# A fused decoder layer on one core: where the last batch's outer products and the last piece of the first tile plan stand

### What does this kernel compute?

```python
# attention (16 heads of 64)
sim  = einsum('bhid,bhjd->bhij', q, k) * SCALE          # causal mask, softmax
out  = (sigmoid(x @ Wg) * einsum('bhij,bhjd->bhid', attn, v)) @ Wout
# retention (16 heads of 8); q and k rotated by position
scores = einsum('bhsd,bhtd->bhst', q, k) * D            # D = gamma ** (s - t), s >= t
out    = einsum('bhst,bhtd->bhsd', scores, v)
# mixture of experts: 12 experts, 3 for each token
topw, sel = top_k(x @ Wg, 3);  cw = one_hot(sel) weighted by softmax(topw)
h = gelu(einsum('bsd,edh->ebsh', x, Wup) + bup)         # 128 -> 512
y = einsum('ebsh,ehd->ebsd', h, Wdown) + bdown          # 512 -> 128
# x = x + attention(norm(x)); x = x + retention(norm(x)); x = x + experts(norm(x))
```

### What was edited?

On GpSimd the two products of the last batch stood in a row between the second-last and the last `retained` of batch B-2. Now the first one stands behind the last send of batch B-3, and the second one behind `keep(B - 2)`. On DVE the third piece of the first plan moves from behind step 4 to behind step 5.

```diff
             retained(B - 2, 0)
             send(B - 3, 4)
-            for t in range(T):
-                products(t, kv_last).then_inc(p_kv, 1)
             retained(B - 2, 1)
             send(B - 3, 5)
+            products(0, kv_last).then_inc(p_kv, 1)
             keep(B - 2)
+            products(1, kv_last).then_inc(p_kv, 1)
             pack(B - 2)
...
                 step(b, b - 1, None, None, s, link)
-                if s < 5:
-                    early_plan(s - 2, link)
+                if s in (2, 3, 5):
+                    early_plan((2, 3, 5).index(s), link)
```

### What did one profiled run look like?

One profiled execution on the slowest core, in us unless ns is written; L12 is line 12 of the kernel. 1 busy time (PEld: TensorE's weight loads), 2 busy tenths in 40 slices (PEclk: granted clock), 3 DMA queues, 4 the chain that ended last, 5 costly groups with the idle time before them and its releaser, 6 DMA issues.

```text
span 533.7 us, 12663 instructions
## 1 busy us (share of the span) xinstructions
PE 476.1 (89%) x3683; PEld 392.7 (74%) x3683; DVE 398.3 (75%) x1359; ACT 340.0 (64%) x1012; POOL 265.8 (50%) x409
## 2 busy tenths in 40 slices
PE   2889999999999999999999999858886799999990
PEld 1767786776787677678687678536765799999990
DVE  4665477888887887888788888788799566555557
ACT  3558865866875776586586687526345577777760
POOL 3400014256267356545625636752575756666664
PEclk9989999999999999999999999978997999999997
DMA  8300000000000000000000000003754798887666
GB/s 274 94 2 1 1 1 2 2 18 18 5 15 15 10 2 24 13 0 25 10 5 15 20 5 16 16 25 101 226 177 146 205 255 252 233 225 231 200 170 160
DMA packets 58197, 42.88 MB, mean 80 GB/s; under 512 B 5059, under 2 KB 51447, under 8 KB 58160
## 3 DMA queue, kind: packets, MB, share of 16 engines
q1 hardware_dynamic: 53904, 35.42, 23.5%
q0 software_dynamic: 3824, 6.49, 3.6%
q10 hardware_dynamic: 432, 0.53, 0.4%
HBM read 31.70 MB, written 12.16 MB: 82 GB/s over the span
## 4 chain that ended last, share of the span: by engine, by line
PE 56%; DVE 15%; ACT 8%; issue 7%; SPq 6%; POOL 5%; DMA 3%; DVEq 0%; POOLq 0%; ACTq 0%
PE zb L766 8%; PE sc L805 6%; PE ob L834 6%; PE ob L1021 5%; PE zb L1021 5%; PE xb L883 4%; PE sc L766 4%; PE tb_a L766 3%; PE xb L908 3%; PE tb_b L766 3%; ACT pT L639 2%; PE tb_a L818 2%; PE tb_b L818 2%; PE sc L799 2%; ACT p_sb L632 2%
## 5 line engine op out<-in xcount | busy, mean ns | idle before, releaser
L623 ACT ACTIVATE qk<-zb 128x512 f32<-128x512 f32 x64 | 38.2, 598 | 73.6 <-PE zb L766 73.6
L572 POOL DMA_INDIRECT results_by_token<-y_sb,row_i x70 | 70.3, 1004 | 27.7 <-issue 27.4
L492 POOL TENSOR_TENSOR spare_p<-tri 128x1 f32<-128x1 f32 x71 | 15.0, 211 | 122.3 <-DVE xn L1214 66.7
L630 ACT ACTIVATE p_sb<-sc,nmx 128x128 f32<-128x128 f32 x128 | 47.0, 368 | 31.1 <-DVE nmx L1133 30.7
L805 PE MATMUL sc<-qk 64*128 64x256 f32 (+1 forms) x512 | 61.7, 361 | 0.2 <-ACT qk L623 0.2
L632 ACT ACTIVATE p_sb<-sc,nmx 128x256 f32<-128x256 f32 x128 | 61.0, 476 | 0.0
L834 PE MATMUL ob<-pT,v_sb 128*64 128x256 f32 (+1 forms) x512 | 57.7, 348 | 0.4 <-DVE oT L1151 0.4
L805 PEld LDWEIGHTS sc<-qk 64*128 64x128 f32 x512 | 45.8, 193 | 16.1 <-issue 10.6
L505 POOL DMA_INDIRECT tokens_by_expert<-packed,slot_i x48 | 47.9, 998 | 8.6 <-issue 7.3
L1151 DVE TENSOR_TENSOR oT<-ob,pT 128x256 f32<-128x256 f32 x64 | 26.9, 420 | 28.2 <-PE ob L834 28.2
L834 PEld LDWEIGHTS ob<-pT,v_sb 128*64 128x64 f32 x512 | 31.9, 139 | 19.8 <-issue 10.0
(11 more groups left out here) (273 smaller groups left out, 1453.4 us busy)
## 6 DMA issues: line engine op xcount, KB each, us to landing
wup_sb<-in_L_ffn_Wup SPq DMA_DIRECT2D x35, 256.0 KB, 3.0
wdn_sb<-in_L_ffn_Wdown SPq DMA_DIRECT2D x35, 256.0 KB, 3.9
xg<-tokens_by_expert SPq DMA_DIRECT2D x35, 130.0 KB, 3.5
tokens_by_expert<-padding SPq DMA_DIRECT2D x12, 260.0 KB, 3.4
results_by_token<-y_sb,row_i POOLq DMA_INDIRECT x70, 3.7
wkv_sb<-in_L_attn_Wkv SPq DMA_DIRECT2D x2, 512.0 KB, 6.2
ctx_b<-in_ctx SPq DMA_DIRECT2D x8, 128.0 KB, 2.1
out<-x_all SPq DMA_DIRECT2D x4, 256.0 KB, 2.3
```

The lines of the kernel that those rows point to most:

```text
L572: pool.indirect_dma_start(out=ys, out_offset=bass.IndirectOffsetOnAxis(ap=row_i[:, u, a:a + 1], axis=0), in_=y_sb[:, u, a, :], in_offset=None,
L630: act.activation(p_sb[:, w, h, 0:P], sc[:, k, S:S + P], ACT.Exp, bias=nmx[:, w, 0, n:n + 1], accum_out=total[:, w, 0, h:h + 1])
```

### How long did it take before?

| | us |
|---|---|
| median of 3 runs | 535.7 |
| lowest and highest | 534.93, 537.68 |
| span of the profiled execution | 533.7 |
| PE busy | 476.1 |
| DVE busy | 398.3 |
| ACT busy | 340.0 |
| GpSimd busy | 265.8 |

### What did the forecast say?

A chain through DVE's 4.61 us wait, sends and padding bounds the kernel. DVE gains 4.44 + 1.5 - 1.45 - 1.83 - 0.35 = 2.3 us; with 1.1 of slack 3.4, so span 530.3, median 532.3 us; range 529.9 to 535.9.

### Did it help?

Faster: a run takes 0.62% less time than it did.

The changed kernel takes 532.33 us (median of 5 runs, 531.07 to 533.99), the kernel before 535.86 in the same rounds. The ratio is 0.9938, with a 95% interval of 0.9916 to 0.996: by that ratio faster by 3.3 us, between 2.1 and 4.5. The span of the profiled execution is 530.3 us against 533.7.

The account below looks back on a forecast made before the run.

Parts of the forecast that it names:

- What goes: At DVE's slow L1074 near 349: with no product behind that send it costs 0.16, so DVE gains 4.44 us.
- What follows on PE: Between `rr` and the second `prod`: PE at full clock instead of half, so `prod` begins 1.5 us sooner.
- The plan's third piece: On DVE, moved behind step 5: takes 2.04 us in either place, no net cost.
- Product 0: Behind the last send of batch B-3: holds DVE at `rg` or `x2b` for 1.0 to 1.9 us, taken as 1.45.
- rival (a): Stall moves whole: DVE held from the send's second half, product 0 costs 0.7 + 1.96, product 1 1.96; 534.8 us; chance 0.22.
- Product 1: Behind `keep`: `xc` on DVE waits for nearly the whole product, 1.83 us, within 0 to 1.96.
- PE's clock behind the wait for `xc`: While PE waits for `xc` its clock may fall again: 0 to 0.7 us lost, taken as 0.35.
- What is late next: At the last batch's sends: DVE replaces the padding as the bound, gaining 1.1 us beyond DVE's own gain.
- (b): Only the profiled execution has the long wait at the old products; gain 1.5, 534.2 us; chance 0.10.
- (c): Products hurt little: DVE's two-SBUF-operand instructions get in first both times; DVE gains 4.4, sends 5.5; 530.2 us; chance 0.11.
- (d): PE's clock falls in the tiles: one stretch takes the gain (535.7 us), from the second on slower (539.1 us); chance 0.07.
- Slower: Whole kernel slower than before by more than 2.7 us; chance 0.08.

Follow-up runs that it names:

- plan_only: Kernel before with only the plan's third piece moved behind step 5, products left in a row as before; 534.74 us, ratio 0.9981.
- product_first: Changed kernel with product 0 ahead of the last send of batch B-3, behind the sums; 533.10 us, ratio 0.9946.
- in_a_row: Changed kernel with both products in a row right behind the last send of batch B-3, ahead of keep; 535.04 us, ratio 0.9975.
- no_products: Changed kernel with a GpSimd instruction on 128x1 elements in place of each of the last batch's products; 528.24 us, ratio 0.9873.
- carry_between: Changed kernel with one GpSimd instruction on 128x1 elements between the last send of batch B-3 and product 0; 533.64 us, ratio 0.9959.
- dve_products: Changed kernel with both products made by DVE, one behind step 0 of the last batch's final round, one behind pad_row; 530.34 us, ratio 0.9914.

### Why was the prediction right, point by point?

The forecast was 532.3 us and the measurement 532.33. The order of events was as forecast: the long wait went, each product held DVE once, and DVE took the padding's place as the bound. Two terms of the sum were clearly mis-sized all the same, both to the side of too much gain, and that the median meets the forecast to 0.03 us is luck: the same kernel measured again stood at 0.9950, which beside the same 535.86 is 533.2.

- **What goes, 4.44.** Right. The wait came back at 4.60 in `plan_only`, where the products stayed, and is gone from that place in every kernel in which they moved.
- **What follows on PE, 1.5.** Right: 4.90 - 3.52 = 1.4, at full clock from 351 to 357.
- **The plan's third piece, 0.** Right as to DVE's sum: without the wait at L1369 it took 0.7 us longer beside GpSimd's sums, and the `rg` that had stood beside them was 0.55 shorter. `plan_only` and the pairs with and without it show no worth that can be measured.
- **Product 0, 1.45 within 1.0 to 1.9.** Too small: 2.61 - 0.17 = 2.4, outside its ends. The step that failed is "DVE starts `rg` at about 357.0 as well": DVE never came to `rg`, because it was held from 0.41 us after the start of the send at the plan's L1369. That is the first half of rival (a), which priced it at 0.7 + 1.96. Its neighbours were named there, send and product, but its price was not put into the term's ends.
- **Product 1, 1.83.** 1.95 - 0.48 = 1.5, within its ends. `keep` parts the products, as the argument against (a) said.
- **DVE to X.** With these, 4.44 + 1.4 - 2.4 - 1.5 = 1.9, less 0.1 for the plan; from P to X the rows give 19.50 - 17.84 or 17.66, so 1.7 to 1.8; my terms had 2.7. (From A it would be 2.1, but 0.2 to 0.4 of that lies ahead of the edit.)
- **PE's clock behind the wait for `xc`, 0.35.** Not shown apart. PE did run at half clock then (0.50 from 359 to 361, behind a pause of 3.84), but X to V was 0.7 us shorter than before in one profile of the changed kernel and 0.4 longer in the other.
- **What is late next, 1.1.** Wrong in size. DVE did take the padding's place as the bound, and the sends started at V. But T followed V by 11.4 us in place of 11.3. The padding's wait of 1.1 us had cost nothing. The first send did start nearer to V, 0.8 us behind it in place of 1.5. But it began 0.50 behind the tiny L492 in place of 0.15; the first and the fourth send started while L1408 and L1366 still ran on DVE and took 1.20 and 1.30 instead of 1.01 and 0.97; from the first to the last start it was 6.98 us in place of 6.41; and the last send took 0.2 longer to land (3.47 against 3.25). I had taken the wait in front of the sends for a cost without asking how fast they go behind it.
- **The whole.** The mechanism's own gain in the profiled executions is therefore 1.7 - 0.1 = 1.6 us, where the sum had 3.4. The other 1.8 us between the spans are 0.85 ahead of A, 0.4 between A and P, and 0.7 between X and V, less 0.1 at the end; in the repeated run of the same kernel these were 0.0, 0.2 and -0.4. The medians of two sets of runs say 3.3 and 2.7, with intervals of 2.1 to 4.5 and 1.8 to 3.6, so 1.6 lies just under both. A part of the measured gain is placed by no row, and where it comes from stays open.
- **Rivals.** (a) came in half: product 0 cost 2.4 us from the send on, product 1 held DVE for less than its own length. (b) is not borne out: the long wait stood in each of three profiles where two products followed a send, and the medians' 3.3 and 2.7 lie above its 1.5. (c) did not occur. (d) happened in small: PE's granted clock was 0.58 on average from 416 to 420, where the same stretch behind T had been at 1.00 before (419.5 to 423.5). In exchange PE has no pause any more behind the one of 2.07 us that ends at 415.37, while before it had one of 1.33 ahead of 427.22; T to end stayed at 117.2 against 117.1. The rule of the Trainium skill (SBUF — State Buffer, section SBUF: two separate sides) that one instruction holds the shared port pair for its whole length, and that whoever starts first gets it, fits `product_first` (1.2 us for the rest of one product) and not `in_a_row` (4.3 us over two).
- **Signs and chances.** No L1074 over 1 us, no pause of PE over 4 us (3.84), a longer `xc` and last sends at V came as named. `rg` and `x2b` of step 6 were not held, the plan was; and PE's gapless stretch began at 415.37, not at about 424. "Slower" had been given 0.08, though only (d), with 0.07, leads there.

What stays open: why a send with a product somewhere behind it holds DVE from 0.3 to 0.5 us after its start on. It isn't the send alone (`no_products`), nor the product alone (`product_first`), nor their direct neighbourhood (`carry_between`).

### What carries over to other kernels?

Where GpSimd and DVE run beside each other, price a large GpSimd instruction by what DVE stands still, not by GpSimd's idle time: two of 1.96 us, apart, cost 3.5 us here, and 2.35 us of DVE's own work laid in a wait for PE cost about 0.4 (0.9881 against 0.9873, with 0.002 to 0.003 to either side). Try not to let such an instruction follow an indirect DMA of GpSimd: ahead of it the wait was 1.2 us shorter, though the time of `product_first` does not show it. And when a wait in front of a group of DMAs goes away, check how fast they go without it before counting it as won.

### What did the runs show of the hardware?

- A VectorE instruction that comes 0.3 to 0.5 us after the start of an indirect DMA of GpSimd (0.98 us), with a product of 128x1024 elements behind it, was held until that product ended. This happened in all eight profiles with a send and then such a product, at 0.30 to 0.48 us; held instructions wrote as little as 128x2 elements. In one of the eight, with a 128x1 instruction between, an instruction at 0.40 still passed.
- Held in this way it also waited through a second product right behind the first (4.60, 4.60 and 4.51 us), while one that came when the first product had started got in between (1.99 and 1.50 us).
- With an instruction of 128x1 elements in place of the product, the same place in the send held nothing (0.17 us).
- GpSimd's indirect DMAs are slowed in turn, by a VectorE instruction with two SBUF operands that still runs when they start: 1.20 us where it ran on for 0.30 us (L1408), 1.30 for 0.46 (L1366), 1.88 for 1.00 (the product that DVE made in `dve_products`), against 0.97. Every send of more than 1.1 us in the thirteen profiles started beside one. An instruction that reads one operand from PSUM did not slow the send (1.01 us with 0.64 of `prod`, L1196, still to run), nor did one with two SBUF operands that started after it (0.97 us, L1365 at 409.62).
